# Maxima transposed in the fifth half step of an image, the second output transposition moved to the sixth

### Which function is being tuned?

```python
h = patches @ W.T + b                                   # 64 x 196 x 256
x = layernorm(h)
Q, K, V = x @ Wq, x @ Wk, x @ Wv                        # 16 heads of 16
term1 = einsum('bhqd,bhkd->bhqk', Q, K)
term2 = einsum('bhqd,kd->bhqk', Q, r)                   # r: sinusoids of the distance
scores = (term1 + (u.K) + rel_shift(term2 + v.r)) / sqrt(16)
attn = softmax(scores)
h = h + einsum('bhqk,bhkd->bqhd', attn, V).reshape(...) @ Wo + bo
h = h + ffn(layernorm(h))     # top 2 of 8 experts with a capacity, and a shared expert
```

### Which lines change?

The half steps 4 and 5 trade their small steps. The transposition of the maxima, their copy and their four DMAs move from half step 5 to 4; the second output transposition, its denominators and sums on VectorE and its normalisation on GpSimd (`ott` with t = 1) move from 4 to 5. The waits that guard `psM` follow: the transposed maxima wait for the first half's last sum, the second output transposition for the copy of the maxima. ScalarE's `en` and GpSimd's `ev` stay in half step 5, ahead of the normalisation in GpSimd's order.

```diff
-        TAIL = {1: ("ott", 0), 2: ("at", 0), 3: ("wo", 0), 4: ("ott", 1), 5: ("mtr", 0), 6: ("at", 1), 7: ("wo", 1)}
+        TAIL = {1: ("ott", 0), 2: ("at", 0), 3: ("wo", 0), 4: ("mtr", 0), 5: ("ott", 1), 6: ("at", 1), 7: ("wo", 1)}
...
-                    if c == 1 and q == 2 and known(k, -1, IMAGES - 1):
+                    if c == 0 and q == 2 and known(k, -1, IMAGES - 1):
                         g1, u1 = (g + 1) % 2, (r + 4) // 8 % 2
                         sp.wait_ge(mrow_ok.sem, mrow_ok.at(k + 1))
...
                     if what == "mtr" and known(k, -1, IMAGES - 1):
-                        pe.wait_ge(num_ok.sem, num_ok.at(k - 1))
+                        pe.wait_ge(h1_ok.sem, h1_ok.at(k - 1, 1))
                         pe.wait_ge(mch.sem, mch.at(k + 1))
...
                             (pe.wait_ge(h1_ok.sem, h1_ok.at(k - 1, 1)) if t else pe.wait_ge(h1_ok.sem, h1_ok.at(k - 2)))
+                            if t and known(k, -1, IMAGES - 1):
+                                pe.wait_ge(mrow_ok.sem, mrow_ok.at(k + 1))
                             pe.wait_ge(ot_ok.sem, ot_ok.at(s - 3 if t else s - 1))
...
                             pe.wait_ge(attn_ok.sem, attn_ok.at(k - 1, t + 1))
-                            if t and known(k, -1, IMAGES - 1):
-                                pe.wait_ge(mrow_ok.sem, mrow_ok.at(k + 1))
```

### Where does the old version spend its time?

The page is one execution under the profiler, slowest core; times in us unless marked ns, Lnnn a source line. Parts: engine busy times, 40 slices in busy tenths (PEclk is TensorE's granted clock), DMA queues, the critical chain, the costliest instruction groups (busy, mean ns, idle before and its releaser), DMA issues. The chain is left out here.

```text
span 3274.2 us, 106570 instructions
## 1 busy us (share of the span) xinstructions
PE 2944.4 (90%) x43750; PEld 2213.8 (68%) x43835; DVE 2240.8 (68%) x5627; ACT 1647.5 (50%) x3331; POOL 1875.7 (57%) x2093
## 2 busy tenths in 40 slices
PE   7999998399999999999999947799999899999998
PEld 6887777277777777777777712466666666666665
DVE  5888787567777777777777647776333377777775
ACT  5677776156656655656666634444444322222221
POOL 2545455256666666666666634546677156666666
PEclk9999999589999999999999969899999999999999
DMA  5776766636666555556665346333675443778432
GB/s 163 225 217 207 218 206 186 167 109 164 156 160 157 152 147 147 148 156 166 166 165 156 95 138 201 98 78 82 166 176 170 98 82 71 110 112 112 74 57 37
DMA packets 594705, 466.07 MB, mean 142 GB/s; under 512 B 289385, under 2 KB 571549, under 8 KB 593780
## 3 DMA queue, kind: packets, MB, share of 16 engines
q1 hardware_dynamic: 549528, 430.82, 50.2%
q0 software_dynamic: 44736, 29.00, 5.3%
HBM read 230.00 MB, written 212.77 MB: 135 GB/s over the span
## 5 line engine op out<-in xcount | busy, mean ns | idle before, releaser
L2035 POOL DMA_INDIRECT out<-ex_y,ex_rows x248 | 413.2, 1666 | 298.6 <-DVE ex_y L2138 242.2
L892 DVE TENSOR_REDUCE p_mx<-p_psS 98x2 f32<-98x390 f32 (+1 forms) x1024 | 527.6, 557 | 0.0
L833 ACT ACTIVATE p_after<-p_psF 98x392 f32<-98x392 f32 x512 | 254.8, 498 | 475.6 <-PE p_psF L985 465.0
L836 ACT ACTIVATE p_probs<-p_psE 98x392 f32<-98x392 f32 x1024 | 450.1, 496 | 0.8 <-PE p_psE L995 0.8
L777 POOL TENSOR_SCALAR_AFFINE_SELECT p_after<-p_after 98x392 f32<-98x392 f32 x512 | 275.0, 537 | 288.6 <-ACT p_after L833 288.0
L886 DVE COPY_PREDICATED p_psS<-p_later,p_psS 98x62 f32<-98x62 uint32 x1024 | 217.8, 226 | 275.0 <-PE p_psS L967 178.7
L961 PE MATMUL p_psS<-p_K,p_L 96*32 96x96 bf16 (+7 forms) x8192 | 315.8, 226 | 54.6 <-DVE p_later L873 31.6
L781 POOL TENSOR_SCALAR_AFFINE_SELECT p_probs<-p_probs 98x392 f32<-98x392 f32 x512 | 275.0, 537 | 86.7 <-ACT p_probs L836 85.5
L970 PE MATMUL p_psS<-p_K,p_U 96*32 96x194 bf16 (+6 forms) x7168 | 310.0, 219 | 8.8 <-issue 8.8
L1008 PE MATMUL p_psO<-p_probs,p_v 98*32 98x196 f32 x4096 | 292.0, 353 | 2.8 <-issue 2.5
L961 PEld LDWEIGHTS p_psS<-p_K,p_L 96*32 96x32 bf16 (+1 forms) x8192 | 245.3, 96 | 66.0 <-DVE p_later L873 31.7
(11 more groups left out here) (291 smaller groups left out, 8943.0 us busy)
## 6 DMA issues: line engine op xcount, KB each, us to landing
scratch_stack<-p_st SPq DMA_DIRECT2D x64, 784.0 KB, 6.5
p_L<-scratch_stack SPq DMA_DIRECT2D x192, 196.0 KB, 4.5
p_U<-scratch_stack SPq DMA_DIRECT2D x192, 196.0 KB, 4.4
scratch_xe<-p_zero SPq DMA_DIRECT2D x32, 1152.0 KB, 6.5
p_x<-in_x SPq DMA_DIRECT2D x16, 1344.0 KB, 11.0
p_x<-in_x SPq DMA_DIRECT2D x16, 1008.0 KB, 9.0
p_K<-scratch_stack SPq DMA_DIRECT2D x64, 196.0 KB, 4.4
p_vraw<-scratch_v SPq DMA_DIRECT2D x32, 392.0 KB
```

The costliest lines, as they stand in the source:

```text
L833: act.activation(after[c][:].rearrange("p h t -> p (h t)"), psF[:, 0:4 * TILE], ACT.Exp, scale=DK ** -0.5).then_inc(p_ok.sem, 1)
L836: act.activation(probs[c][:, b, :], psE[:, b, 0:PAIR], ACT.Exp, scale=DK ** -0.5).then_inc(p_ok.sem, 1)
L892: nc.vector.tensor_reduce(mx[g1][:, c, 4 * q1 + 2 * b:4 * q1 + 2 * b + 2], own, AX.X, ALU.max).then_inc(s_max.sem, 1)
L2035: nc.gpsimd.indirect_dma_start(out=d["out"], out_offset=bass.IndirectOffsetOnAxis(ap=rows[w][0:height, at:at + 1], axis=0), in_=y[u][0:hei ...
```

### What were the times without the change?

| | before |
|---|---|
| median of the runs | 3269.28 us |
| profiled execution | 3275.91 us, span 3274.2 us |
| TensorE matmul busy | 2944.4 us (90%) |
| VectorE / ScalarE / GpSimd busy | 2240.8 / 1647.5 / 1875.7 us |
| mean granted clock of TensorE | 0.952 of full speed |
| TensorE busy, 1200 to 1400 us | 186.68 of 200 us, clock 0.94 |
| DMA share, 1200 to 1400 us | 0.59 |

### What happened to the run time?

Slower: a run takes 2.2% more time than it did.

The changed kernel takes 3344.1 us (median of four runs, 3334.98 to 3354.5) against 3270.03 us before: ratio 1.0218, 95% interval 1.0186 to 1.0251. It is slower by 74 us, on the far side of the forecast of 3240 us. The profiled execution has a span of 3342.2 us (before: 3274.2 us).

A forecast was written before the change was run, and what follows sets the result against it. TensorE was taken to bound the attention. Minus 90 us for the maxima's waits and half clock, plus 63 us for the normalisation, net taken as minus 30 us, gave 3240 us, range 3205 to 3285.

The forecast's parts named there:

- The wait for the maxima goes: Mid-pair in attention: maxima half a step ahead let the stack loads start about 2 us sooner, as much as the wait.
- It is worth 90 us: TensorE in attention: 55 us of waits for the maxima and 45 us of half clock, most expected to go.
- The clock term: Half clock behind each of TensorE's waits for the maxima: some 6 us costing about 3, estimated 45 us in all.
- TensorE waits about 1.0 us an image for the normalisation, 63 us: Second half's tail: GpSimd's normalisation stands behind ev, so TensorE waits about 1.0 us in each of 63 images.
- Waits as short as this show no fall of the clock in the windows I read: TensorE's new waits of about 1.0 us for the normalisation: no clock loss counted behind them.
- The rival: DMA throughput holds the loads, mid-pair wait stays, 63 us and some clock loss added: 3325 us; slower by over 0.2%: 0.19.

The follow-up runs named there:

- the new wait removed: The changed kernel with GpSimd's normalisation ahead of ev in half step 5, nothing left out: 3251.52 us, ratio 0.9953 to the kernel before.

### Why was the prediction wrong?

**Main cause.** The change puts GpSimd's normalisation of the second output half behind ev (GpSimd's product of ScalarE's `en` and V, 1.06 us) in the same half step, and TensorE then waits for it, mostly 1.23 us, in nearly every image, 66.6 us in all. Behind most of these waits the granted clock falls from 1.00 to 0.50, from 2.4 to 1.2 GHz, for 3.4 us or more. With these two GpSimd operations swapped and the rest of the change kept, the kernel took 3251.5 us in place of 3344.1 us. With the normalisation put behind ev in the kernel before, and nothing else changed, it took 3393.0 us in place of 3272.1 us.

**The wait for the maxima goes: right.** The prediction said that SyncE's order, and not VectorE, made the maxima late in the middle of a pair, and that half a step would be enough. TensorE's wait for them between 700 and 1840 us fell from 38.1 us to none. It isn't only because TensorE comes later: with the new wait removed the maxima still cost only 1.2 us, and SyncE has about 1 us to spare before them where it had 0.04 us.

**It is worth 90 us (55 us of waits and 45 us of clock, nearly all to go): too large.** With the new wait removed, the attention of the profiled execution is 36.3 us shorter than before (1195.4 against 1231.7 us), and the medians differ by 20.6 us; that profiled execution was the fastest of its ten. Between 700 and 1840 us the clock lost fell by 28.8 us (47.6 to 18.8), but the idle time by 17.2 us only (79.7 to 62.5): waits for which the profile shows no releaser rose from 28.9 to 46.8 us. The sum had taken some of these for waits for the maxima, to get from 38.1 to 55 us, and they did not go. Sending the zeros of the expert rows two positions later did not remove them (59.6 us), so their cause is open. The clock term was too large as well, for it took each wait for the maxima to be followed by half clock. In the kernel before 13 of the 23 were, all of 1.4 us or more, and the clock lost behind them was 30.5 us, not 45.

**TensorE waits about 1.0 us an image for the normalisation, 63 us: right.** It was 1.23 us and 66.6 us. A link that the sum left out is ScalarE's `en`, which waits for the same sums and comes ahead of ev.

**"Waits as short as this show no fall of the clock in the windows I read": the step that failed.** On the strength of it the sum had nothing for the clock behind the new waits. Of the kernel before it is true: between 700 and 1840 us it has 29 waits of TensorE of 0.45 to 1.4 us, and none was followed by half clock (of 9 waits of 1.4 to 2.0 us 5 were, and all 13 of 2.0 us or more). It did not carry over to a wait for the normalisation that comes once in each image. Between 700 and 1840 us the half-clock stretches rose from 18 to 40 and the clock lost from 47.6 to 95.9 us. Set against the changed kernel with the two operations swapped, the order costs 110.4 us of attention in the profiled executions (1305.8 against 1195.4 us). In the window of 1140 us it is 31.0 us of idle time (93.5 - 62.5) and 77.1 us of clock (95.9 - 18.8). The clock is the larger part. So the measured loss is a gain of 36.3 us, where the sum had 90, less a price of 110.4 us, where it had 63: together the 74.1 us by which the attention grew. The sum's own terms gave minus 27 us, and minus 30 was taken.

The same waits, counted by what follows each (waits over 0.45 us for the normalisation, 700 to 1840 us, with the clock full before them), and for comparison all waits of 1.0 to 1.4 us in the kernel before, whatever they are for:

| kernel | waits | mean | half clock within 2 us |
|---|---|---|---|
| before, waits of 1.0 to 1.4 us | 10 | 1.24 us | 0 |
| changed, ev in two parts | 53 | 0.80 us | 2 |
| changed | 45 | 1.21 us | 29 |
| before, normalisation behind ev | 43 | 1.46 us | 35 |

Length alone doesn't decide it: 10 waits of 1.24 us in the kernel before had no fall behind them, and 29 of 45 of nearly the same length in the changed kernel had one. What sets them apart, their place in the half step or their coming in every image, is not shown. With the place kept, length counts. Cutting each wait by 0.4 us, with ev in two parts, gave back 84 us of the median (3344.1 to 3260.1 us), though 43.5 us of waits were left. The Trainium skill tells in "TensorE: Matmul & The Clock Gate", section "A second HAM failure mode: psum-queue depth-cycling", of a kernel whose TensorE idled briefly between groups of matmuls, often enough that its clock swung between the two levels, at a cost in throughput. The 29 falls behind 45 waits of 1.21 us agree.

**The rival came out, for another reason.** The strongest slow outcome was put at 3325 us, with the wait for the maxima staying. The time was 3344.1 us with that wait gone; the clock made up for it. That 3325 us was also low by its own terms: 63 us on top of 3269 us is 3332 us before any clock is lost.

### What carries over to other kernels?

When a small step moves to another slot, list for each engine what already stands in that slot ahead of it, and ask whether the order there can be swapped: here two operations of 1.06 and 0.62 us in the wrong order turned a gain of some 20 us into a loss of 74. When TensorE bounds a stage, price a new wait twice, for its idle time and for the half-clock stretch that may stand behind it. The kernel before can't rule the second out, even by waits of the same length: there 10 waits of 1.24 us on average had no fall behind them, in the changed kernel 29 of 45 waits of 1.21 us had one. So give the range both ends, here none and 1.7 us or more for each wait. Where a wait can't be removed, shortening it can be worth more than the time cut from it. Waits without a releaser that stand at a hot spot of the DMAs are not to be booked to the wait next to them.

### What did the runs show of the hardware?

The cost of a wait isn't in proportion to its length, nor set by its length alone. 43.5 us of waits of 0.80 us went with 18.8 us of clock lost; 55.0 us of waits, mostly 1.23 us each, went with 95.9 us. In the kernel before, 10 waits of 1.0 to 1.4 us at other places were followed by no half clock. In the changed kernel 27 of the 40 half-clock stretches are 3.5 to 4 us long and cost 1.7 us each, more than the wait of 1.23 us; most others are 7 us or longer.

TensorE stood still for mostly 1 to 3 us, about once a pair of images, with nothing in the profile that it waited for: 46.8 us of 1140 us in the kernel with the normalisation ahead of ev. The DMA section of that kernel's page shows that instructions travel as DMAs too:
```profile
q8 instruction: 321, 5.26, 0.7%
```
The Trainium skill says in "Runtime: NRT & Kernel Launch", section "Instruction fetch mechanics", that each sequencer fetches its instructions over a DMA queue of its own, and that a taken branch can make it wait for the fetch. No run here shows that these waits are such fetches.
